# Cross-attention and quantized feed-forward: all lists in a new order, one weight block turned by a transfer, two steps moved to GpSimd

### Which function is being tuned?

```python
# x: (4, 2048, 512), ctx: (4, 77, 512), mask: (4, 2048, 77)
q = layernorm(x) @ Wq.T + bq;  k = ctx @ Wk.T + bk;  v = ctx @ Wv.T + bv
attn = q @ k.T / sqrt(512)
attn = where(mask == 0, -inf, attn);  attn = softmax(attn)
x = x + (attn @ v) @ Wo.T + bo
h = quant(layernorm(x)) @ quant(w_fc).T + b_fc          # w_fc: (2048, 512)
h = gelu(h)                                             # exact
x = x + quant(h) @ quant(w_proj).T + b_proj             # w_proj: (512, 2048)
# quant: blocks of 32 along the last axis share the exponent of their largest
# magnitude; mantissas are rounded to 3 bits
```

### What does the change do?

All lists (loads, GpSimd, ScalarE, TensorE, VectorE) get a new order. First-layer blocks are loaded first, and two second-layer blocks are rounded before the first normalized rows. Block wp 3 is turned by one transposing transfer, in place of 16 TensorE transposes and two ScalarE copies. The mask term and the scaling of the probabilities are made on GpSimd; a power of -1 takes the place of the reciprocal, and a multiplication of the negated maximum by 4 and by 1/4, in one VectorE operation, that of the flag for rows without a key. The semaphores of the first-layer products, their seeds and their GELUs are split by half of the hidden width.

```diff
 QUANT = [
-    ("wfc", 0), ("wfc", 1), ("wfc", 2), ("wfc", 3), ("x", 0), ("wp", 0), ("wp", 1), ("x", 1), ("wp", 2),
+    ("wfc", 0), ("wfc", 1), ("wfc", 2), ("wfc", 3), ("wp", 0), ("wp", 1), ("x", 0), ("x", 1), ("wp", 2),
     ("wp", 3), ("x", 2), ("x", 3),
 ]
...
+W_FLIPPED = (3,)
...
+            def wflip(n):
+                i = PLACE["wp", n]
+                sp.wait_ge(q_done, i + 1)
+                sp.dma_start_transpose(wpT[:, n * KC:(n + 1) * KC, :].rearrange("p c (r f) -> p (c r) f", f=P),
+                                       q_val[:, i % Q_RING, :]).then_inc(w_flipped[n], 16)
...
 
-            load("wk")
             load_part(0)
             load_part(1)
+            load_part(2)
+            load_part(3)
+            load_weights(1)
+            load("ctx")
+            load("wk")
             load("bias")
-            load_part(2)
-            load("ctx")
+            load_weights(2)
+            load_weights(3)
             load("columns")
+            load("wq")
             load_rows(0)
-            load_part(3)
-            load("wq")
-            load_weights(1)
-            load_weights(2)
-            load_rows(1)
+            load_weights(4)
             load("wv")
             load("wo")
-            load_weights(3)
+            load_weights(5)
+            load_rows(1)
             load("bo")
-            load_weights(4)
             load("bfc")
-            for n in range(5, 8):
-                load_weights(n)
+            load_weights(6)
+            load_weights(7)
             flip(0)
+            wflip(3)
             flip(1)
-            store(0)
             flip(2)
-            store(1)
             flip(3)
             flip(4)
+            store(0)
+            store(1)
+            flip(5)
+            flip(6)
             store(2)
-            flip(5)
             store(3)
-            flip(6)
-            for n in range(4, 8):
-                store(n)
+            store(4)
+            store(5)
+            store(6)
+            store(7)
...
             def mask_bias(g):
 
+                pool.wait_ge(mask_loaded[g], 16)
+                nc.gpsimd.tensor_scalar(mask_add[g].rearrange("p t k -> p (t k)"), mask_in[g][:, :],
+                                        0.0, MASKED, ALU.is_equal, ALU.mult).then_inc(mask_step, 1)
                 pool.wait_ge(mask_step, g + 1)
                 pool.wait_ge(job_out, outs_through(JOB["key_bias", 0]))
                 nc.gpsimd.tensor_tensor(
...
 
-            def alive(g):
-
+            def probs_divided(g):
                 r = slice(g * TILES, (g + 1) * TILES)
-                pool.wait_ge(any_key, g + 1)
-                nc.gpsimd.tensor_tensor(live[:, 1, r], live[:, 0, r], consts[:, 1:2].broadcast_to([P, TILES]), ALU.pow)\
-                    .then_inc(live_step, 1)
-                pool.wait_ge(live_step, g + 1)
-                nc.gpsimd.tensor_tensor(live[:, 2, r], live[:, 1, r], live[:, 0, r], ALU.mult).then_inc(live_ready, 1)
+                pool.wait_ge(exp_done, (g + 1) * TILES)
+                nc.gpsimd.tensor_tensor(rsum[:, r], ssum[:, r], consts[:, 1:2].broadcast_to([P, TILES]), ALU.pow)\
+                    .then_inc(rsum_ready, 1)
+                pool.wait_ge(rsum_ready, g + 1)
+                nc.gpsimd.tensor_tensor(sc[g][:, :, :], sc[g][:, :, :], spread(rsum[:, r], S2), ALU.mult)\
+                    .then_inc(probs_scaled, 1)
 
             def rest_of_bias(n):
...
             prepare()
             w_scale("wfc", 0)
+            w_scale("wfc", 1)
+            w_scale("wfc", 2)
+            w_scale("wfc", 3)
+            rest_of_bias(0)
+            mask_bias(0)
             rstd_1(0)
-            w_scale("wfc", 1)
-            mask_bias(0)
-            rest_of_bias(0)
-            w_scale("wfc", 2)
-            alive(0)
-            w_scale("wfc", 3)
+            w_scale("wp", 0)
+            probs_divided(0)
+            w_scale("wp", 1)
+            mask_bias(1)
+            rest_of_bias(1)
             rstd_2(0)
-            mask_bias(1)
             rstd_1(1)
             rstd_2(1)
-            rest_of_bias(1)
-            w_scale("wp", 0)
-            alive(1)
-            w_scale("wp", 1)
+            probs_divided(1)
+            w_scale("wp", 2)
+            w_scale("wp", 3)
             h_scales(0)
-            w_scale("wp", 2)
             rstd_2(2)
-            w_scale("wp", 3)
             h_scales(1)
+            h_scales(2)
             rstd_2(3)
-            for n in range(2, 8):
-                h_scales(n)
+            h_scales(3)
+            h_scales(4)
+            h_scales(5)
+            h_scales(6)
+            h_scales(7)
 
         @block.scalar
         def _(act):
...
+            turn("wfc", 0, 0)
+            turn("wfc", 0, 1)
             job("k", 0)
+            warm(7)
+            warm(7)
+            warm(6)
+            turn("wfc", 1, 0)
             warm(2)
-            for n in range(0, 3):
-                job("xT0", n)
+            job("k", 1)
+            job("k", 2)
+            job("k", 3)
+            turn("wfc", 1, 1)
             warm(2)
             warm(2)
-            for n in range(1, 4):
-                job("k", n)
-            turn("wfc", 0, 0)
+            job("key_bias", 0)
             job("keys", 0)
-            job("key_bias", 0)
+            job("xT0", 0)
+            job("xT0", 1)
             job("key_mean", 0)
-            turn("wfc", 0, 1)
+            turn("wfc", 2, 0)
+            job("xT0", 2)
             job("xT0", 3)
             warm(2)
-            for n in range(0, 4):
-                scores(0, n)
+            scores(0, 0, 1)
+            turn("wfc", 2, 1)
+            turn("wfc", 3, 0)
+            scores(0, 2)
+            turn("wfc", 3, 1)
             job("v", 0)
-            turn("wfc", 1, 0)
-            for n in range(1, 4):
-                job("v", n)
+            job("v", 1)
+            scores(0, 3)
+            job("v", 2)
+            job("v", 3)
+            values()
+            turn("wp", 0, 0)
             ready_bank(0, 0)
-            turn("wfc", 1, 1)
-            values()
             job("xT1", 0)
+            job("xT1", 1)
+            job("xT1", 2)
             probs_turned(0)
-            job("xT1", 1)
+            turn("wp", 0, 1)
...
             def scores_live(g):
+
                 r = slice(g * TILES, (g + 1) * TILES)
                 dve.wait_ge(sc_max, g + 1)
-                nc.vector.tensor_scalar(live[:, 0, r], nmax[:, r], -0.5 * MASKED, None, ALU.is_le).then_inc(any_key, 1)
-
-            def probs_scale(g):
-                r = slice(g * TILES, (g + 1) * TILES)
-                dve.wait_ge(exp_done, (g + 1) * TILES)
-                dve.wait_ge(live_ready, g + 1)
-                nc.vector.tensor_tensor(ssum[:, r], ssum[:, r], live[:, 2, r], ALU.mult).then_inc(sum_live, 1)
-                dve.wait_ge(sum_live, g + 1)
-                nc.vector.reciprocal(rsum[:, r], ssum[:, r]).then_inc(rsum_ready, 1)
-                dve.wait_ge(rsum_ready, g + 1)
-                nc.vector.tensor_tensor(sc[g][:, :, :], sc[g][:, :, :], spread(rsum[:, r], S2), ALU.mult)\
-                    .then_inc(probs_scaled, 1)
+                nc.vector.tensor_scalar(nmax[:, r], nmax[:, r], BEYOND, 1.0 / BEYOND, ALU.mult, ALU.mult)\
+                    .then_inc(max_marked, 1)
...
             prepare()
             quant_max("wfc", 0)
-            ln1_bn(0, 0)
-            ln1_bn(0, 1)
             quant_out("wfc", 0)
-            mask_term(0)
-            ln1_bn(0, 2)
-            ln1_bn(0, 3)
+            quant_max("wfc", 1)
+            quant_out("wfc", 1)
+            quant_max("wfc", 2)
+            quant_max("wfc", 3)
+            quant_out("wfc", 2)
+            quant_out("wfc", 3)
+            ln1_bn(0, 0, 1)
+            centre_keys()
+            ln1_bn(0, 2, 3)
             ln1_aggr(0)
-            quant_max("wfc", 1)
-            quant_max("wfc", 2)
-            centre_keys()
-            ln1_bn(1, 0)
-            mask_term(1)
-            quant_out("wfc", 1)
+            quant_max("wp", 0)
+            quant_out("wp", 0)
             scores_out(0)
             scores_max(0)
-            quant_out("wfc", 2)
             scores_live(0)
-            ln1_bn(1, 1)
-            quant_max("wfc", 3)
-            probs_scale(0)
+            quant_max("wp", 1)
+            ln1_bn(1, 0, 1)
             values_out()
-            quant_out("wfc", 3)
+            ln1_bn(1, 2)
+            quant_out("wp", 1)
             ln2(0)
-            ln1_bn(1, 2)
             ln1_bn(1, 3)
+            ln2_shift(0)
             ln1_aggr(1)
-            ln2_shift(0)
             ln2(1)
             quant_max("x", 0)
-            quant_max("wp", 0)
+            ln2_shift(1)
             x_scale(0)
-            ln2_shift(1)
+            quant_out("x", 0)
             scores_out(1)
-            quant_out("x", 0)
+            quant_max("x", 1)
             scores_max(1)
-            quant_max("wp", 1)
+            x_scale(1)
```

(161 more changed lines are left out.)

130 lines of the change are left out of this document (56 added, 74 removed).

### Where does the old version spend its time?

How to read it: one execution, slowest core, us unless ns; L and a number is a source line. 1 busy time by engine, 2 the same in 40 slices (tenths; PEclk the granted TensorE clock), 3 DMA queues, 4 the chain that set the end, 5 groups by cost and what they waited for, 6 DMA issues and landing times.

```text
span 153.9 us, 2021 instructions; the slowest of 8 cores (147.9 to 153.9 us)
## 1 busy us (share of the span) xinstructions
PE 130.4 (85%) x741; PEld 77.6 (50%) x749; DVE 114.2 (74%) x135; ACT 91.4 (59%) x139; POOL 46.0 (30%) x59
## 2 busy tenths in 40 slices
PE   2994938999999799389895969989799999997990
PEld 0332838998983458353432534454345444443540
DVE  4050399809599989999999899998999799955000
ACT  0004610015156887989899999978996838334411
POOL 7000022234005037219001962906202804520000
PEclk9999996555999999956999999999999999999999
DMA  4989999998798170000700070000729089389103
GB/s 147 261 269 310 261 369 334 307 321 289 212 331 253 57 263 10 2 4 10 263 0 0 0 145 0 4 0 0 145 83 202 2 154 204 70 186 174 68 0 136
DMA packets 22855, 22.49 MB, mean 146 GB/s; under 512 B 16366, under 2 KB 16750, under 8 KB 21950
## 3 DMA queue, kind: packets, MB, share of 16 engines
q1 hardware_dynamic: 22846, 22.37, 52.5%
HBM read 16.37 MB, written 2.10 MB: 120 GB/s over the span
## 4 chain that ended last, share of the span: by engine, by line
DVE 39%; PE 25%; DMA 11%; issue 9%; POOL 9%; SPq 3%; ACT 2%; POOLq 0%; DVEq 0%
DVE h_top L1077 11%; DVE q_raw L1061 11%; DMA w_in<-in_w_fc 7%; DVE q_val L1071 6%; PE fc_ps L771 5%; PE fc_ps L759 4%; DVE h_val L1086 4%; DMA hqT<-h_val 4%; PE turn_ps L722 3%; PE attn_ps L791 3%; PE attn_ps L893 2%; PE proj_ps L779 2%; PE proj_ps L893 2%; POOL h_pow L351 2%; POOL q_mid L340 2%
## 5 line engine op out<-in xcount | busy, mean ns | idle before, releaser
L853 PE MATMUL fc_ps<-wfcT,xqT 128*128 128x512 bf16 x124 | 30.6, 393 | 2.8 <-ACT fc_ps L563 1.2
L853 PEld LDWEIGHTS fc_ps<-wfcT,xqT 128*128 128x128 bf16 x128 | 12.3, 100 | 17.7 <-issue 3.7
L1086 DVE SCALAR_TENSOR_TENSOR h_val<-hid,h_val 128x2048 bf16<-128x2048 f32 (+1 forms) x9 | 18.4, 2049 | 3.0 <-POOL h_val L353 3.0
L722 PE MATMUL turn_ps<-identb,q_val 128*128 128x128 bf16 x160 | 13.3, 233 | 8.6 <-DVE q_val L1071 8.6
L575 ACT ACTIVATE hid<-fc_ps 128x1024 f32<-128x1024 f32 x16 | 16.4, 1026 | 4.6 <-PE fc_ps L853 4.4
L1061 DVE SCALAR_TENSOR_TENSOR q_raw<-w_in,q_mid 128x2048 bf16<-128x2048 f32 x8 | 18.4, 2301 | 0.7 <-POOL q_mid L340 0.7
L351 POOL TENSOR_SCALAR h_pow<-h_top 128x64 f32<-128x64 int16 x8 | 9.3, 1159 | 31.5 <-DVE h_top L1077 26.6
L722 PEld LDWEIGHTS turn_ps<-identb,q_val 128*128 128x128 bf16 x160 | 11.2, 106 | 14.0 <-DVE q_val L1071 11.2
L1077 DVE TENSOR_REDUCE h_top<-hid 128x64 f32<-128x2048 f32 x8 | 18.1, 2276 | 0.0
L893 PE MATMUL proj_ps<-wpT,hqT 128*128 128x512 bf16 x66 | 15.7, 379 | 0.9 <-DMA hqT<-h_val 0.9
L563 ACT ACTIVATE fc_ps<-bfc 128x1024 f32<-128x1024 f32 x16 | 16.3, 1027 | 0.1
(11 more groups left out here) (103 smaller groups left out, 215.4 us busy)
## 6 DMA issues: line engine op xcount, KB each, us to landing
w_in<-in_w_proj SPq DMA_DIRECT2D x4, 1024.0 KB, 6.5
w_in<-in_w_fc SPq DMA_DIRECT2D x3, 1024.0 KB, 17.3
xin<-in_x SPq DMA_DIRECT2D x2, 1024.0 KB, 14.8
out<-x SPq DMA_DIRECT2D x8, 256.0 KB, 2.6
hid<-in_WkT SPq DMA_DIRECT2D x1, 1024.0 KB, 6.3
w_in<-in_w_fc SPq DMA_DIRECT2D x4, 256.0 KB, 7.5
x<-in_WqN SPq DMA_DIRECT2D x1, 1024.0 KB, 12.5
x<-in_WvT SPq DMA_DIRECT2D x1, 1024.0 KB, 15.5
```

Of the source, the lines that this page charges most:

```text
L722: mm = nc.tensor.transpose(turn_ps[k % 2][:, j * P:(j + 1) * P], src[:, col:col + P], identb[:, :])
L853: mm = nc.tensor.matmul(fc_ps[u][:, j * E:(j + 1) * E], xqT[:, T, c, :], wfcT[:, c, cols], start=False, stop=(c == KC - 1), skip_group_che ...
L1086: nc.vector.scalar_tensor_tensor(out=h_val[:, n % H_RING, b.start * BLK:b.stop * BLK].rearrange("p (b j) -> p b j", j=BLK), in0=hid[n % HI ...
```

### What were the times without the change?

| | |
|---|---|
| time, median of 2 runs | 154.43 us (153.19 to 155.67) |
| the profiled execution's own time, and its span on the slowest core | 155.64 us, 153.9 us |
| spans of the 8 cores | 147.9 to 153.9 us |
| busy: PE, DVE, ACT, POOL | 130.4, 114.2, 91.4, 46.0 us |
| DVE busy from 20 to 40, 40 to 60, 60 to 80, 80 to 100, 100 to 120 us | 14.71, 18.05, 19.83, 19.28, 18.91 us |
| read from memory by the core | 16.37 MB |
| DVE mask term, each of 2 (L1093) | 0.31 us |
| DVE scaling of the probabilities, each of 2 (L1142, L1144, L1146) | 0.15, 0.18, 0.48 us |
| POOL power for the probabilities, each of 2 (L384) | 2.02 us |

### What happened to the run time?

Run time went down by 6.0%.

| | before | after |
|---|---|---|
| time, median | 155.21 us (10 runs) | 145.1 us (11 runs, 144.81 to 146.14) |
| the profiled execution's own time, and its span | 155.64 us, 153.9 us | 145.16 us, 143.4 us |
| ratio after to before, 95% interval | | 0.940 (0.935 to 0.944) |
| busy: PE, DVE, ACT, POOL | 130.4, 114.2, 91.4, 46.0 us | 128.9, 113.2, 89.8, 54.1 us |

A forecast was written before the change was run, and what follows sets the result against it. VectorE was taken to bound the kernel from 18 us on: 11.6 - 5.2 = 6.4 us further, plus at most 2.2 us; with 4 to 5 us reaching the end, 154.4 - 4.8 = 149.6 us, range 146 to 154.

The forecast's parts named there:

- VectorE's lead: VectorE's whole list: 6.4 us further, plus at most 2.2 us of work taken away; last product near 132 instead of 140.6.
- additional blocks: VectorE before the first second-layer norm: six weight blocks worked through instead of four, 11.6 us more work by then.
- the second-layer norm slips: First layer norm of the attention's output: late rows and a GpSimd power push it from 53.8 us to about 59.
- mask and scaling work: Mask and scaling of the attention's probabilities: 2.2 us of work taken from VectorE, at most.
- The GpSimd power on the attention's path: Path of the probabilities: a GpSimd power of 2.02 us now lies on it and helps delay the layer norm.
- not all of that reaches the end: Kernel's end: TensorE, busy 14.89 of 15 us from 120 to 135, lets only 4 to 5 us through.
- the first-layer products begin at 68 to 70 us: TensorE's first-layer products: they still begin at about 68 to 70 us, no earlier than before.
- The block turned by a transfer: TensorE: gets about 2 us back from turns that the transfer makes or that come earlier.
- The tail: Last two hidden tiles: tile 6 is scaled before the maximum of tile 7, 2.2 us sooner.
- The strongest way to the other side: Second rows land near 52 us, attention slips 6 us more, TensorE's clock low, VectorE's lead idled away: about 156 us.

### Why was the prediction wrong in size?

It said 149.6 us, 146 to 154. Measured were 145.1 us, a ratio of 0.940 (0.935 to 0.944). The direction was right, and so was the engine whose list matters; the part of VectorE's lead that reaches the end was not, nor were three terms inside the sum.

**The main cause** is that VectorE, which works down a list in order and is busy almost without a pause to the last hidden tile, gets its first weight block at once and has two second-layer blocks to round (5.8 us each) while keys and attention are made. With those two blocks put back behind the first normalized rows, and everything else of the change kept, the kernel took 155.06 us, 10.0 us more than after the change, on all eight cores. With only the start put back, by loading 2 MB ahead of the first block, it took 151.6 us, 6.5 us more, again on all cores. The parts don't add up, since each needs the others: without the filling VectorE stands idle until late rows and their attention are there, and with the old order of the loads under the new lists the kernel took 165.42 us, 10 us more than before the change.

**A second cause, which the prediction did not have,** is on the slowest core, and the slowest core sets the time. Before the change the cores took 147.9 to 153.9 us in one execution. On the slowest, TensorE's clock was granted at the 1.2 GHz level from 28 to 36 us, the product of keys and query weight took 7.04 us instead of 3.75, and VectorE waited 4.58 us for the keys and 1.59 for the attention products. Three cores whose clock stayed at 0.97 or more from 20 to 60 us had no such wait and took 147.9 to 148.6 us. After the change the clock falls between 12 and 24 us, ahead of that product, on all eight cores, and they take 142.1 to 143.4 us. Over all executions the fastest core gained 5.6 us and the slowest 9.7. With the new lists and only the start put back the median core took what it took before the change, 148.7 us, and the slowest 149.9 instead of 153.1. So of the 10 us some 6.5 are the early start, shown by that run, and the rest, read from the cores' spans, is the slow core's delay. That the new order of TensorE's list moved the fall of the clock is argued: no run put that list back alone.

**VectorE's lead: right in size, by misses that offset each other.** The prediction had its last product end near 132 us instead of 140.6, a lead of 8.6 us; it ends at 131.3, a lead of 9.3. The sum was 11.6 us of additional blocks, less 5.2 us by which the second-layer norm slips, and 2.2 us of mask and scaling work. The norm slipped by 1.8 us on the slowest core, and only because 4.58 and 1.59 us of waits at the low clock had delayed it before; against the cores that had kept the clock (47.4 to 48.0 us) it slipped by 6 to 8 us. On those three cores VectorE's lead is only 2.6 to 4.7 us, and their spans fell by 4.7 to 6.2. The mask and scaling term came to nothing. So 3.4 us too much in one place and 2.2 in another nearly cancelled, which is luck. The GpSimd power on the attention's path took 1.04 and 1.01 us; the 2.02 of the prediction was the mean of 1.04 and 3.00.

**The step that failed: "not all of that reaches the end".** The prediction took the 99% busy TensorE of 120 to 135 us as a wall and let 4 to 5 us of the 8.6 through. All 9.3 us of VectorE's lead came through, and the span shrank by 10.5 us. The kernel before shows it already: its VectorE ended between 133.9 and 140.6 us by core, and each core ended 13.3 to 14.2 us behind that, with TensorE 99% or more busy from 120 to 135 us on all of them. TensorE was full in that stretch because VectorE had held its products back to there: from 60 us to the end it had 13.6 us of idle time on the slowest core before the change and has 7.1 now. The experiment on this is weaker. With 13 of the turns in the kernel before made twice, 5.9 us of extra work, the ratio to the kernel before was 1.012 (0.993 to 1.032), 1.9 us longer and not told from nothing; the fastest core took 148.1 us with it and 147.2 without. Nor did the first-layer products begin at 68 to 70 us; they began at 66.3, before the change at 68.5, and TensorE's granted clock from 60 to 80 us was 1.00 of its full 2.4 GHz instead of 0.83, as some of that stretch ran at the 1.2 GHz level before.

**The block turned by a transfer: mis-sized, on the wrong engine.** It was counted with the turns as about 2 us of TensorE. With the block turned by TensorE again the kernel took 148.28 us, 3.2 us more. ScalarE's two copies, 1.93 us, sit in a stretch (80 to 100 us) where it is busy 98% of the time; its last normalization comes 2.6 us later, VectorE waits 2.57 us for that instead of 0.39, and its last product ends at 133.8 us, 2.6 later.

**The tail: right.** Scaling tile 6 ahead of tile 7's maximum was to bring 2.2 us. With the old order the kernel took 147.47 us, 2.4 us more: VectorE then stands 3.11 us for the last GELU.

**Mask and scaling on GpSimd: nothing.** The prediction gave them 2.2 us at most. With both back on VectorE the kernel took 145.4 us, the ratio 0.936 against 0.940. For the first half of the rows the trace shows their work in a wait that VectorE has anyway (1.14 us for the output bias).

**The strongest way to the other side** was that the second rows land near 52 us and TensorE's clock stays low. They were there when VectorE came to them, at 48.5 us; the core's transfers ran at 335 GB/s from 20 to 40 us, against the 280 reckoned with. The clock did fall to 1.2 GHz, but between 12 and 24 us, where TensorE had the first turns, the first quarter of the keys and products on constants to do. It was the kernel before that had the low clock where it costs.

**Left open:** how much of the 6.5 us of the early start belongs to the filling, as the later start also delays the blocks that fill, and which edit keeps the fall of the clock away from the keys.

### What carries over to other kernels?

When one engine works a list in order, order its list by when data can be there, and let each wait be filled with work that is needed later; then move the loads with the list, never alone. An engine that is 99% busy in one late stretch need not be the limit: it may have had idle time earlier, and the full stretch be what was held back to there. Sum its work and its idle time from the first dependent product to the end. Where the time is that of the slowest core, compare the cores of one execution first: what only some of them wait for is a cause of its own, and their different ends show, without a further run, what an earlier end is worth. Moving a small step off the bounding engine brought nothing here where that engine would have waited.

### What did the runs show of the hardware?

In the kernel after, GpSimd operations that began while VectorE worked on two tensors in SBUF stretched until VectorE was done. GpSimd and VectorE, each from the timeline:

```profile
111.89 0.44 POOL L362 TENSOR_SCALAR h_pow<-h_top 128x64 f32<-128x64 int16 x1 [7.40 <-DVE h_top L1112]
...
120.33 1.95 POOL L362 TENSOR_SCALAR h_pow<-h_top 128x64 f32<-128x64 int16 x1 [1.38 <-DMA hqT<-h_val]
```

```profile
119.70 2.28 DVE L1121 SCALAR_TENSOR_TENSOR h_val<-hid,h_val 128x2048 bf16<-128x2048 f32 x1
```

The same operation took 0.44 us while VectorE stood idle, and 1.95 us when it began inside a scaled addition of VectorE on two tensors; it ended 0.3 us after that. The Trainium skill, "SBUF — State Buffer", section "SBUF: two separate sides", says that the two engines share a pair of ports as an exclusive lock, and that a VectorE operation with two inputs from SBUF, if it starts first, holds it for its whole length against a GpSimd operation that reads SBUF. The trace agrees here: VectorE's operation began 0.63 us earlier.

The mask comparison on 128x308 integers took 0.31 us on VectorE and 2.12 and 3.72 us on GpSimd. The longer one, and the VectorE operation beside it:

```profile
51.75 3.72 POOL L371 TENSOR_SCALAR mask_add<-mask_in 128x308 f32<-128x308 int32 x1
```

```profile
52.08 2.27 DVE L1092 SCALAR_TENSOR_TENSOR q_raw<-w_in,q_mid 128x2048 bf16<-128x2048 f32 x1
```

VectorE was at work on two inputs for part of both, so what the comparison takes on GpSimd alone was not measured. Both ended 1.12 us after the VectorE operation that they had met (33.67 and 54.35 us), so 1.1 us is an estimate of it. The longer one had begun 0.33 us ahead of that operation and was held up all the same, while VectorE took its usual 2.27 us: as far as the rough times of GpSimd allow, the order of the starts did not decide there.
